# Gathering the two halves of the responsibilities into one set of columns

## The chip, the cores and the metric

One core of one Trainium2 chip runs the whole program. The time is device microseconds of an execution. Three runs of the kernel before gave 694.34, 698.26 and 701.34 us; their median, 698.26 us, is what the change is measured against.

## The reference

The input is 16 images of 256 channels by 1024 positions (32 by 32). Two blocks are applied one after the other, each behind a group norm over 32 groups and each with a residual. The first is an expectation-maximisation attention with 32 bases: a 1x1 convolution, then three rounds of

```
z  = softmax(x_t @ m)                    # responsibilities, 1024 x 32
z_ = z / (EPS + z.sum(axis=1))
m  = xf @ z_                             # the gather: 256 x 32
m  = m / (EPS + norm(m, axis=1))
```

and then `relu(m @ z.T)`, a second 1x1 convolution and a batch norm. The second block is a non-local block without softmax, whose products are arranged so that only 128x128 and 256x256 maps are built for an image.

## The kernel before

The matrix products are made in float16 pairs: a value is held as hi + lo, and a product as hi*hi + hi*lo + lo*hi, accumulated in float32. So each operand is split after it is made, and each product is three matmuls.

Images are worked on in eight pairs, and the work of several pairs overlaps in "slots". Slot t holds the three rounds of pair t, the convolution and second group norm of the images before (names with `a` and `b`), the second block of images still earlier (`p`, `q`), and the first group norm and round-0 logits of pair t+1 (`g`). Slots -1 to 2 are written out, slots 3 to 6 are one loop body run four times, slots 7 to 9 are written out again. In the order of the program each engine has one list of steps per slot, written by hand (`slot` of each engine), and runs it strictly in that order; semaphores that count steps tie the engines together. There is no planner.

A round r of pair t is this chain:

- TensorE `round_logits` (L1248): 128 matmuls of 32 columns into PSUM bank 0.
- VectorE `soft_shift` (L881), ScalarE `exps` (L451), VectorE `soft_prob` (L892), ScalarE `z_hi` (L459), VectorE `soft_lo` (L905): the softmax. `zz` then holds, for each image and each of the 8 tiles of 128 positions, z hi (q = 0) and z lo (q = 1), 32 columns each.
- TensorE `gather` (L1279): 32 matmuls of the transposed x lo with z hi, 32 columns each (L1288); 16 matmuls for the mass, the sums of z over the positions (L1298); then 32 matmuls of the transposed x hi with z hi and z lo side by side, 64 columns each (L1305). This last pass leaves two halves, q = 0 and q = 1, in separate columns of bank 1.
- VectorE `mean_mass` (L913): three small steps that end in `imass`, the scale per basis, and `ratio`; then `mean_v` (L925), which is four steps: a reduction adds the two halves into `vsum` (L928), one multiplication writes v hi in float16 (L932), the same multiplication writes the full v in float32 (L933), and a subtraction gives v lo (L935).
- TensorE `apply_w1` (L1310), VectorE `square_u` (L937), TensorE `square_norms`, ScalarE `rsqrt`, VectorE `normalise` and, but for the last round, `next_bases` on both engines.

Around the gather the order on TensorE differs by round. In round 0 the next steps are a `result` of an earlier image and two `rebuild`s, then `apply_w1`. In round 1 it is `phi_g` (p, 1, 1), then `apply_w1`. In round 2 it is `apply_ww`, `conv2` (b, 1), the first `transpose_z`, `apply_w1`, then the second `transpose_z`, which needs `rec_lo` (b, 3) of VectorE (L992). On VectorE `mean_mass` and `mean_v` stand together; in round 2 a copy of the responsibilities (L1163) stands ahead of them, and behind them come `rec_lo`, `add_x`, `uu_parts`, `group_x1`, `square_u`, `affine_x1` (L866 to L869), and more. ScalarE's `norm_x1` (L535) needs that `affine_x1`, and TensorE's `phi_g` (a, 0, 0) (L1431) needs ScalarE's results behind it.

GpSimd makes the lo halves of x (L430) and of the first block's output (L412), each a subtraction of 1024 columns, and two small powers (L406, L422). On SP the transposes by DMA of the next pair's x (L328) wait for the third gather of this pair (L335), since they overwrite what it reads. ScalarE's `z_hi` of a later round waits for the gather before it (L463).

PSUM bank 0 holds the logits and, while these are not in use, `mass`, `iden`, `vsum`, the full v and the full m. Bank 1 holds v, u, the products for the next bases and the squared norms.

Of the kernel before, what the change touches and what calls it, by code (L numbers as in the profile page):

```python
# [27 lines left out]
ALU = mybir.AluOpType  # L28
ACT = mybir.ActivationFunctionType
AX_X = mybir.AxisListType.X  # L30

P = 128
CT = 2
C = CT * P
N = 1024
NT = N // P
HALF = N // 2
K = 32
PAIR = 2
K2 = PAIR * K  # L40
# [59 lines left out]
def build(nc, x_dram, pack_dram, out_dram):  # L100
    B = x_dram.shape[0]
    with ExitStack() as ctx:  # L102
        def sb(name, shape, dt=F32):
            return ctx.enter_context(nc.sbuf_tensor(name, shape, dt))

        def steps(name, names):
            return Steps(ctx.enter_context(nc.semaphore(name)), names)
# [57 lines left out]
        xth, xtl = (sb(f"xt_{i}", [P, PC, NT, P], F16) for i in "hl")  # L165
        lmax, esum, erec = (sb(i, [P, PAIR, NT]) for i in ("lmax", "esum", "erec"))
        lg, ex, prob = (sb(i, [P, PAIR, NT, K]) for i in ("lg", "ex", "prob"))
        zz = sb("zz", [P, PAIR, NT, 4, K], F16)
        mass, imass, ratio = (sb(i, [P, K2]) for i in ("mass", "imass", "ratio"))
        vh, vl = (sb(f"v_{i}", [P, CT, K2], F16) for i in "hl")  # L170
        u, usq, mf = (sb(i, [P, CT, K2]) for i in ("u", "usq", "mf"))
        tiny = sb("tiny", [P, 1])
        lnn, rsq, ny, nyy, norm, den, iden = (sb(i, [P, K2]) for i in ("lnn", "rsq", "ny", "nyy", "norm", "den", "iden"))
# [25 lines left out]
        ps = ctx.enter_context(nc.psum_tensor("ps", [P, 8, 512], F32))  # L199
# [2 lines left out]
        mass_ps = ps[:, 0, 0:K2]  # L202

        iden_ps = ps[:, 0, K2:2 * K2]
        vsum_ps, vf_ps, m_ps = (ps[:, 0, a:a + CT * K2].rearrange("p (c k) -> p c k", c=CT) for a in (128, 256, 384))
        v_ps = ps[:, 1, 0:2 * CT * K2].rearrange("p (c i q k) -> p c i q k", c=CT, i=PAIR, q=2)
        mp_ps = ps[:, 1, 0:CT * K2].rearrange("p (c k) -> p c k", c=CT)
        bm_ps = ps[:, 1, CT * K2:CT * K2 + K2]
        u_ps = ps[:, 1, 256:256 + CT * K2].rearrange("p (c k) -> p c k", c=CT)
# [22 lines left out]
        def soft_names(r):  # L232
            return [f"max{r}", f"shift{r}0", f"shift{r}1", f"sum{r}0", f"sum{r}1", f"erec{r}", f"prob{r}0", f"prob{r}1",
                    f"zlo{r}0", f"zlo{r}1"]

        def base_names(r):
            return [n + str(r) for n in ("mass", "imass", "ratio", "vsum", "vhi", "v", "vlo", "u0", "u1", "sq", "ny", "nyy",
                                         "norm", "den", "iden", "mhi", "m", "mlo")]

        def next_names(r):  # L240
            return [n + str(r) for n in ("mphi", "bmhi", "mplo", "bmlo")]
# [4 lines left out]
        act_s0 = steps("act_s0", ["exp00", "exp01", "zhi00", "zhi01"])  # L246
        pe_s0 = steps("pe_s0", ["logits0"])
        vec_em = steps("vec_em", base_names(0) + next_names(0) + soft_names(1) + base_names(1) + next_names(1)
                       + soft_names(2) + ["zdup"] + base_names(2) + ["mdup"])
        act_em = steps("act_em", ["ln0", "rsq0", "exp10", "exp11", "zhi10", "zhi11", "ln1", "rsq1",  # L250
                                  "exp20", "exp21", "zhi20", "zhi21", "zt0", "zt1", "ln2", "rsq2", "mt"])
# [436 lines left out]
        def _(dve):  # L688
# [236 lines left out]
            def mean_v(e, r):  # L925

                dve.wait_ge(*pe_em(e, f"v{r}"))
                nc.vector.tensor_reduce(vsum_ps.rearrange("p c (i k) -> p (c i) k", i=PAIR),  # L928
                                        v_ps.rearrange("p c i q k -> p (c i) k q"), AX_X, ALU.add).then_inc(vec_em.sem, 1)
                dve.wait_ge(*vec_em(e, f"vsum{r}"))  # L930
                per_mass = imass[:, :].unsqueeze(1).to_broadcast([P, CT, K2])
                nc.vector.tensor_tensor(vh[:, :, :], vsum_ps, per_mass, ALU.mult).then_inc(vec_em.sem, 1)  # L932
                nc.vector.tensor_tensor(vf_ps, vsum_ps, per_mass, ALU.mult).then_inc(vec_em.sem, 1)  # L933
                dve.wait_ge(*vec_em(e, f"v{r}"))
                nc.vector.tensor_tensor(vl[:, :, :], vf_ps, vh[:, :, :], ALU.subtract).then_inc(vec_em.sem, 1)  # L935

            def square_u(e, r):  # L937
# [120 lines left out]
            def slot(t, em, cv, lp, lq, gn):  # L1058
# [6 lines left out]
                if em:  # L1065
                    mean_mass(t, 0)
                    mean_v(t, 0)
# [42 lines left out]
                if em:  # L1110
                    mean_mass(t, 1)
                    mean_v(t, 1)
# [46 lines left out]
                if em:  # L1159

                    dve.wait_ge(*vec_em(t, "zlo21"))
                    zp = zz[:, :, :, :, :].rearrange("p i t q k -> p (i t) (q k)")
                    nc.vector.tensor_copy(zp[:, :, 2 * K:4 * K], zp[:, :, 0:2 * K]).then_inc(vec_em.sem, 1)  # L1163
                    mean_mass(t, 2)
                    mean_v(t, 2)
# [67 lines left out]
        def _(pe):  # L1233
# [7 lines left out]
            def with_lo(operand, out, terms):  # L1241

                for i, (a, b) in enumerate(terms):
                    p, q = (a[0], b[1]) if operand == RHS else (a[1], b[0])
                    last = nc.tensor.matmul(out, p, q, start=False, stop=i == len(terms) - 1, skip_group_check=True)  # L1245
                return last
# [32 lines left out]
            def gather(e, r):  # L1279

                soft, hi = (vec_em, act_em) if r else (vec_s0, act_s0)
                for i in range(PAIR):
                    if r == 0:
                        pe.wait_ge(xtl_turned[i], (e + 1) * 16)
                    pe.wait_ge(*hi(e, f"zhi{r}{i}"))
                    for tile in range(NT):
                        for ct in range(CT):
                            nc.tensor.matmul(v_ps[:, ct, i, 0, :], xtl[:, CT * i + ct, tile, :], zz[:, i, tile, 0, :],  # L1288
                                             start=i == tile == ct == 0, stop=False, skip_group_check=True)
                if r == 0:  # L1290
                    for i in range(PAIR):
                        pe.wait_ge(xth_turned[i], (e + 1) * 16)
                    pe.wait_ge(*pool_w(0, "ones16"))
                for i in range(PAIR):
                    pe.wait_ge(*soft(e, f"zlo{r}{i}"))
                for tile in range(NT):
                    for q in range(2):
                        last = nc.tensor.matmul(mass_ps, ones16[:, :], zz[:, :, tile, q, :], start=tile == q == 0,  # L1298
                                                stop=tile == NT - 1 and q == 1)
                last.then_inc(pe_em.sem, 1)  # L1300

                for i in range(PAIR):
                    for ct in range(CT):
                        for tile in range(NT):
                            last = nc.tensor.matmul(v_ps[:, ct, i, :, :], xth[:, CT * i + ct, tile, :],  # L1305
                                                    zz[:, i, tile, 0:2, :], start=False, stop=tile == NT - 1,
                                                    skip_group_check=True)
                last.then_inc(pe_em.sem, 1)

            def apply_w1(e, r):  # L1310
# [189 lines left out]
            for out, terms in chunks:  # L1500
                last = with_lo(RHS, out, terms)
            last.then_inc(pe_w.sem, 1)

            def slot(t, em, cv, lp, lq, gn):
                a, b, p, q, g = t * PAIR - 2, t * PAIR - 1, t * PAIR - 3, t * PAIR - 5, t + 1

                if em:
                    gather(t, 0)
# [42 lines left out]
                if em:  # L1551
                    gather(t, 1)
# [40 lines left out]
                if em:  # L1593
                    gather(t, 2)
# [96 lines left out]
```

## Time and profile before

| | kernel before |
|---|---|
| runs | 694.34, 698.26, 701.34 us (median 698.26) |
| the profiled execution | 703.65 us, span 701.8 us |
| TensorE matmul busy | 558.9 us, 80% |
| VectorE busy | 543.7 us, 77% |
| ScalarE busy | 381.2 us, 54% |
| GpSimd busy | 158.9 us, 23% |
| mean granted TensorE clock | 0.905 |

The span runs from the first instruction to the last; the execution's own time is 1.85 us more. Matmuls overlap, so that a matmul's duration is longer than the distance between two of them; the distance is what counts for a stretch of many. The clock is given as a share of 2.4 GHz, and in a given moment it is either 1.0 or 0.5.

The columns are: a window or a start in microseconds from the span's start, then durations; for a group of instructions "x" is their count. A bracket at the end of a line of the timeline is the idle time of that engine just before it and what ended it.

### The profile page before, as it was taken

To read this page: it belongs to the slowest core of one execution; us is meant where nothing else is said; L and a number is where in the kernel's file an instruction comes from. 1 tells how busy PE (TensorE), PEld (TensorE's weight loads), DVE (VectorE), ACT (ScalarE), POOL (GpSimd) and SP (SyncE) were. 2 spreads that over 40 slices of the span, in tenths; PEclk is the share of its full clock that TensorE was granted. 3 is DMA by queue.
4 is the path that set the end of the run, shared out by engine and by line. 5 is a ranking of instruction groups with operands and counts; after the bars stand their busy time and mean duration, and the time that the engine had idled before them with its cause. 6 is when DMAs were issued, how large, how long until landed. Compare 5 with 4: busy or idle time off the path is not lost. (4 is left out here: it accounts for less than half of the span.)

```text
span 701.8 us, 19101 instructions
## 1 busy us (share of the span) xinstructions
PE 558.9 (80%) x7434; PEld 378.6 (54%) x7434; DVE 543.7 (77%) x1489; ACT 381.2 (54%) x612; POOL 158.9 (23%) x99
## 2 busy tenths in 40 slices
PE   0255557788988898878988699876988999889886
PEld 0145445555765665545665466654665667445543
DVE  5667678968899888976898588985899789867632
ACT  4416526753875387635775178643876343555342
POOL 1500400340224021602043020520234020320220
PEclk9985578888999999997999699997999999999999
DMA  6750470390039204930079002860058004111022
GB/s 249 108 193 2 82 220 2 92 270 1 2 126 225 104 2 150 184 154 3 2 206 276 5 2 81 175 228 4 3 160 173 32 2 152 61 61 61 6 84 91
DMA packets 80258, 70.74 MB, mean 101 GB/s; under 512 B 67616, under 2 KB 67616, under 8 KB 80032
## 3 DMA queue, kind: packets, MB, share of 16 engines
q1 hardware_dynamic: 80160, 69.39, 35.2%
q8 instruction: 67, 1.10, 0.7%
q14 instruction: 31, 0.25, 0.1%
HBM read 35.83 MB, written 16.78 MB: 75 GB/s over the span
## 5 line engine op out<-in xcount | busy, mean ns | idle before, releaser
L412 POOL TENSOR_TENSOR x_l<-x,x_h 128x1024 f16<-128x1024 f32 x32 | 68.9, 2154 | 110.7 <-ACT x_h L543 109.4
L430 POOL TENSOR_TENSOR x_l<-xs,x_h 128x1024 f16<-128x1024 f32 (+1 forms) x32 | 69.6, 2189 | 89.6 <-ACT x_h L530 89.6
L1011 DVE SCALAR_TENSOR_TENSOR pg_l<-ps,pg_h 128x512 f16<-128x512 f32 x64 | 43.7, 684 | 37.3 <-ACT pg_h L483 37.2
L535 ACT ACTIVATE x<-x,gshift,gscale 128x1024 f32<-128x1024 f32 x32 | 39.5, 1234 | 57.3 <-DVE gshift L869 57.3
L483 ACT ACTIVATE pg_h<-ps 128x512 f16<-128x512 f32 x64 | 38.0, 594 | 53.9 <-PE ps L1245 52.7
L1239 PE MATMUL ps<-wpg_h,x_h 128*128 128x256 f16 x256 | 63.3, 285 | 0.0
L1239 PE MATMUL ps<-wpg_l,x_h 128*128 128x256 f16 x256 | 62.8, 283 | 0.0
L1288 PE MATMUL ps<-zz,xt_l 128*128 128x32 f16 x768 | 24.8, 182 | 43.8 <-ACT zz L468 25.8
L1239 PE MATMUL ps<-x_h,a_h 128*128 128x512 f16 x128 | 50.1, 392 | 6.4 <-DVE a_h L1034 5.9
L493 ACT ACTIVATE ob<-ps,bias 128x512 f32<-128x512 f32 x32 | 21.9, 683 | 58.5 <-PE ps L1245 56.1
L1239 PE MATMUL ps<-rec_h,w2t_h 128*128 128x512 f16 x128 | 50.8, 397 | 1.1 <-DVE x L1003 0.6
L1239 PE MATMUL ps<-rec_h,w2t_l 128*128 128x512 f16 x128 | 50.5, 394 | 0.0
L1239 PE MATMUL ps<-mp_h,x_h 128*128 128x32 f16 x768 | 42.1, 178 | 10.4 <-ACT x_h L530 8.9
L1239 PE MATMUL ps<-x_l,a_h 128*128 128x512 f16 x128 | 49.8, 389 | 0.0
L406 POOL TENSOR_TENSOR rstd<-gv,minus_half 128x2 f32<-128x2 f32 x16 | 11.1, 696 | 170.0 <-DVE gv L833 170.0
L1288 PEld LDWEIGHTS ps<-zz,xt_l 128*128 128x128 f16 x768 | 22.5, 100 | 49.2 <-ACT zz L468 26.6
L1239 PEld LDWEIGHTS ps<-mp_h,x_h 128*128 128x128 f16 x768 | 40.6, 97 | 15.2 <-ACT x_h L530 9.0
L1003 DVE SCALAR_TENSOR_TENSOR x<-ps,xres 128x512 f32<-128x512 f32 x64 | 43.3, 686 | 1.9 <-PE ps L1245 1.5
L1245 PE MATMUL ps<-wpg_h,x_l 128*128 128x256 f16 x256 | 40.7, 284 | 4.5 <-POOL x_l L412 4.4
L522 ACT ACTIVATE xs<-image,gshift,gscale 128x1024 f32<-128x1024 f32 (+1 forms) x32 | 37.3, 1192 | 11.7 <-DVE gshift L857 11.6
L448 ACT ACTIVATE rec_h<-ps 128x512 f16<-128x512 f32 x64 | 35.4, 589 | 14.3 <-PE ps L1381 14.3
L992 DVE SCALAR_TENSOR_TENSOR rec_l<-ps,rec_h 128x512 f16<-128x512 f32 x64 | 41.6, 682 | 1.3 <-issue 0.8
(229 smaller groups left out, 1557.8 us busy)
## 6 DMA issues: line engine op xcount, KB each, us to landing
image<-x_dram SPq DMA_DIRECT2D x16, 1024.0 KB, 7.0
xres<-x_dram SPq DMA_DIRECT2D x16, 1024.0 KB, 7.4
out_dram<-pack SPq DMA_DIRECT2D x16, 512.0 KB, 6.4
out_dram<-ob SPq DMA_DIRECT2D x16, 512.0 KB, 3.1
pack<-pack_dram SPq DMA_DIRECT2D x1, 1280.0 KB, 11.5
pack<-pack_dram SPq DMA_DIRECT2D x1, 939.0 KB, 4.6
xt_h<-x_h SPq DMA_TRANSPOSE x16, 4.5
xt_l<-x_l SPq DMA_TRANSPOSE x16, 5.2
```

What stands on the lines that cost most here:

```text
L412: nc.gpsimd.tensor_tensor(x1l[:, i, ct, :], x1[:, i, ct, :], x1h[:, i, ct, :], ALU.subtract).then_inc(pool_gn2.sem, 1)
L430: nc.gpsimd.tensor_tensor(xl[:, k, 0:n], xs[:, k, 0:n], xh[:, k, 0:n], ALU.subtract).then_inc(pool_gn1.sem, 1)
L448: nc.scalar.activation(rh[:, ct, h * HALF:(h + 1) * HALF], ps[:, 4 + j % 2, :], ACT.Relu).then_inc(act_cv.sem, 1)
L483: nc.scalar.activation(ph[:, 2 * j:2 * j + 2, :].rearrange("p t c -> p (t c)"), ps[:, 4 + j % 2, :], ACT.Copy, scale=S_PHI / (S_XN * S_W)) ...
L522: nc.scalar.activation(xs[:, k, 0:n], x[:, k, 0:n], ACT.Identity, bias=gshift1[:, k:k + 1], scale=gscale1[:, k:k + 1]).then_inc(act_gn1.se ...
L535: nc.scalar.activation(x1[:, i, ct, :], x1[:, i, ct, :], ACT.Identity, bias=gshift2[:, ct:ct + 1], scale=gscale2[:, ct:ct + 1]).then_inc(a ...
L992: nc.vector.scalar_tensor_tensor(rl[:, ct, h * HALF:(h + 1) * HALF], ps[:, 4 + j % 2, :], 0.0, rh[:, ct, h * HALF:(h + 1) * HALF], ALU.max ...
L1003: nc.vector.scalar_tensor_tensor(x1[:, i, ot, h * HALF:(h + 1) * HALF], ps[:, 2 + j % 2, :], 1.0 / (S_M * S_Z * S_W2), xres[:, CT * i + ot ...
L1011: nc.vector.scalar_tensor_tensor(pl[:, 2 * j:2 * j + 2, :].rearrange("p t c -> p (t c)"), ps[:, 4 + j % 2, :], S_PHI / (S_XN * S_W), ph[:, ...
L1239: nc.tensor.matmul(out, p, q, start=start and i == j == 0, stop=False, skip_group_check=True)
L1245: last = nc.tensor.matmul(out, p, q, start=False, stop=i == len(terms) - 1, skip_group_check=True)
L1288: nc.tensor.matmul(v_ps[:, ct, i, 0, :], xtl[:, CT * i + ct, tile, :], zz[:, i, tile, 0, :], start=i == tile == ct == 0, stop=False, skip_ ...
```

## The change

Two things are changed. In `gather`, the last pass no longer takes z hi and z lo side by side: for each tile one matmul of 32 columns multiplies x hi with z hi and a second one multiplies the same x hi with z lo, and both add into the same 32 columns. The pass is then 64 matmuls of 32 columns where it was 32 of 64. In `mean_v` the reduction is gone: the full v is the product of the accumulated columns with `imass`, v hi is a copy of it in float16, and v lo is the difference as before. The places in PSUM move up, since `vsum` is gone and v is half as wide.

```diff
-        vsum_ps, vf_ps, m_ps = (ps[:, 0, a:a + CT * K2].rearrange("p (c k) -> p c k", c=CT) for a in (128, 256, 384))
-        v_ps = ps[:, 1, 0:2 * CT * K2].rearrange("p (c i q k) -> p c i q k", c=CT, i=PAIR, q=2)
+        vf_ps, m_ps = (ps[:, 0, a:a + CT * K2].rearrange("p (c k) -> p c k", c=CT) for a in (128, 256))
+        v_ps = ps[:, 1, 0:CT * K2].rearrange("p (c i k) -> p c i k", c=CT, i=PAIR)
...
-                nc.vector.tensor_reduce(vsum_ps.rearrange("p c (i k) -> p (c i) k", i=PAIR),
-                                        v_ps.rearrange("p c i q k -> p (c i) k q"), AX_X, ALU.add).then_inc(vec_em.sem, 1)
-                dve.wait_ge(*vec_em(e, f"vsum{r}"))
-                per_mass = imass[:, :].unsqueeze(1).to_broadcast([P, CT, K2])
-                nc.vector.tensor_tensor(vh[:, :, :], vsum_ps, per_mass, ALU.mult).then_inc(vec_em.sem, 1)
-                nc.vector.tensor_tensor(vf_ps, vsum_ps, per_mass, ALU.mult).then_inc(vec_em.sem, 1)
+                nc.vector.tensor_tensor(vf_ps, v_ps.rearrange("p c i k -> p c (i k)"),
+                                        imass[:, :].unsqueeze(1).to_broadcast([P, CT, K2]), ALU.mult).then_inc(vec_em.sem, 1)
                 dve.wait_ge(*vec_em(e, f"v{r}"))
+                nc.vector.tensor_copy(vh[:, :, :], vf_ps).then_inc(vec_em.sem, 1)
+                dve.wait_ge(*vec_em(e, f"vhi{r}"))
                 nc.vector.tensor_tensor(vl[:, :, :], vf_ps, vh[:, :, :], ALU.subtract).then_inc(vec_em.sem, 1)
...
-                            nc.tensor.matmul(v_ps[:, ct, i, 0, :], xtl[:, CT * i + ct, tile, :], zz[:, i, tile, 0, :],
+                            nc.tensor.matmul(v_ps[:, ct, i, :], xtl[:, CT * i + ct, tile, :], zz[:, i, tile, 0, :],
...
-                            last = nc.tensor.matmul(v_ps[:, ct, i, :, :], xth[:, CT * i + ct, tile, :],
-                                                    zz[:, i, tile, 0:2, :], start=False, stop=tile == NT - 1,
-                                                    skip_group_check=True)
+                            for q in range(2):
+                                last = nc.tensor.matmul(v_ps[:, ct, i, :], xth[:, CT * i + ct, tile, :],
+                                                        zz[:, i, tile, q, :], start=False,
+                                                        stop=tile == NT - 1 and q == 1, skip_group_check=True)
```

## Rows read from the trace of the kernel before

**Rows 1.** The page's engine totals: busy us, share, instructions.

```profile
PE 558.9 (80%) x7434; PEld 378.6 (54%) x7434; DVE 543.7 (77%) x1489; ACT 381.2 (54%) x612; POOL 158.9 (23%) x99
```

**Rows 2.** Busy time by stretch (PE, PEld, DVE, ACT, POOL, clock, DMA), slot 5.

```profile
418.70:425.90 7.20, 6.81 (x126) 5.84 (x124) 5.41 (x15) 6.91 (x14) 0.00 (x0) 1.00 0.00 0
441.40:457.40 16.00, 14.88 (x248) 10.66 (x248) 15.37 (x40) 11.33 (x13) 9.53 (x6) 0.89 0.88 147
```

**Rows 3.** Waits in 418.7 to 426.5 us: total us, times, longest.

```profile
DVE u L941 <- PE ps L1245: 0.7, 1, 0.7
```

**Rows 4.** Waits in 441.4 to 457.6 us.

```profile
ACT x L535 <- DVE gshift L869: 3.2, 1, 3.2
```

**Rows 5.** Timeline of TensorE ahead of L1431, slots 3 and 5.

```profile
296.07 0.38 PE L1431 MATMUL ps<-brow,sixteens 64*128 64x512 f16 x1 [1.22 <-ACT lnn L474]
...
457.44 0.38 PE L1431 MATMUL ps<-brow,sixteens 64*128 64x512 f16 x1 [1.12 <-ACT lnn L474]
```

**Rows 6.** Timeline, slot 7, round-2 gather at full clock: weight loads.

```profile
592.07 1.00 PEld L1305 LDWEIGHTS ps<-zz,xt_h 128*128 128x128 f16 x32
```

**Rows 7.** Timeline, round logits of slot 5: first and last of 64 matmuls.

```profile
411.90 0.19 PE L1239 MATMUL ps<-mp_h,x_h 128*128 128x32 f16 x1
...
413.49 0.18 PE L1239 MATMUL ps<-mp_h,x_l 128*128 128x32 f16 x1
```

**Rows 8.** Timeline, slot 0, round-1 gather at half clock: weight loads.

```profile
55.04 0.93 PEld L1288 LDWEIGHTS ps<-zz,xt_l 128*128 128x128 f16 x32 [4.89 <-ACT zz L468]
...
56.70 1.78 PEld L1305 LDWEIGHTS ps<-zz,xt_h 128*128 128x128 f16 x32
```

**Rows 9.** Windows of L1305 alone (PE, PEld, clock): slots 5, 5 and 7.

```profile
418.00:422.00 4.00, 1.10 (x32) 1.00 (x32) 1.00 0.00 0
...
395.00:404.00 9.00, 1.90 (x32) 1.79 (x32) 0.50 0.02 5
...
553.00:557.50 4.50, 1.46 (x32) 1.39 (x32) 0.71 0.02 4
```

**Rows 10.** Timeline of VectorE, slot 5, round 1: the four steps of v.

```profile
421.32 0.43 DVE L928 TENSOR_REDUCE ps<-ps 128x128 f32<-128x256 f32 x1
...
421.78 0.29 DVE L932 TENSOR_TENSOR v_h<-ps,imass 128x128 f16<-128x128 f32 x1
...
421.99 0.29 DVE L933 TENSOR_TENSOR ps<-ps,imass 128x128 f32<-128x128 f32 x1
...
422.31 0.29 DVE L935 TENSOR_TENSOR v_l<-ps,v_h 128x128 f16<-128x128 f32 x1
```

**Rows 11.** VectorE lines over the span: ns shortest, median, longest.

```profile
L978 DVE TENSOR_SCALAR mp_h<-ps x16: 277/281/292, 46.7 to 582.0; 128x128 f16<-128x128 f32 x16
...
L1034 DVE CAST a_h<-tmp_w x16: 416/426/1587, 170.1 to 692.1; 128x512 f16<-128x512 f32 x16
...
L922 DVE TENSOR_SCALAR ratio<-imass x24: 195/196/1291, 38.9 to 593.7; 128x64 f32<-128x64 f32 x24
...
L1163 DVE COPY zz<-zz x8: 417/418/2395, 76.9 to 592.5; 128x1024 f16<-128x1024 f16 x8
```

**Rows 12.** Timeline, slot 0, round 1: TensorE behind the steps of v.

```profile
59.50 0.23 PE L1239 MATMUL ps<-v_h,w1t_h 128*128 128x64 f16 x1 [0.85 <-DVE v_h L932]
```

**Rows 13.** Timeline, slot 5, round 2: VectorE's copy and GpSimd.

```profile
443.15 0.42 DVE L1163 COPY zz<-zz 128x1024 f16<-128x1024 f16 x1
443.16 4.48 POOL L430 TENSOR_TENSOR x_l<-xs,x_h 128x1024 f16<-128x1024 f32 x2 [2.57 <-ACT x_h L530]
```

**Rows 14.** Busy by stretch, slot 5: logits, ahead of the clock's fall, after.

```profile
411.90:415.30 3.40, 3.40 (x101) 2.90 (x102) 2.96 (x7) 3.28 (x7) 2.38 (x2) 1.00 0.02 5
...
439.60:443.00 3.40, 1.66 (x61) 1.63 (x61) 3.22 (x7) 2.10 (x5) 0.98 (x1) 0.99 0.63 251
443.00:446.40 3.40, 3.40 (x33) 2.16 (x30) 3.30 (x8) 3.10 (x4) 3.24 (x2) 0.51 0.30 60
```

**Rows 15.** Timeline of TensorE, head of slot 6: the loop's jump.

```profile
476.42 0.88 PE L1288 MATMUL ps<-zz,xt_l 128*128 128x32 f16 x26 [3.13 <-issue]
```

More of the change, by code:

```diff
@@ L236, in base_names @@
         def base_names(r):
-            return [n + str(r) for n in ("mass", "imass", "ratio", "vsum", "vhi", "v", "vlo", "u0", "u1", "sq", "ny", "nyy",
+            return [n + str(r) for n in ("mass", "imass", "ratio", "v", "vhi", "vlo", "u0", "u1", "sq", "ny", "nyy",
                                          "norm", "den", "iden", "mhi", "m", "mlo")]
```

## The prediction

> **What bounds the kernel now.** The totals show TensorE at 80% and VectorE at 77% [rows 1], which doesn't tell which of them a stretch waits for. So I read two stretches of slot 5, behind its gathers of round 1 and of round 2, by their busy times and then by their waits.
>
> Behind round 1 TensorE works 6.81 of 7.20 us and VectorE 5.41 [rows 2]; VectorE stands idle 0.7 us for TensorE's u [rows 3]. TensorE sets the pace there. Behind round 2 VectorE works 15.37 of 16.00 us [rows 2], while ScalarE waits 3.2 us for VectorE's `gshift` [rows 4] and TensorE, one step further, stands 1.12 us ahead of L1431 for ScalarE [rows 5]. VectorE sets the pace there. The gap at L1431 stands in slots 1 to 6, 1.12 us at the least. So the change, which moves work from VectorE to TensorE, should cost in round 1 and pay in round 2.
>
> **TensorE's part.** The last pass of a gather goes from 32 matmuls of 64 columns to 64 of 32. What one costs is its distance to the next, and that depends on the clock.
>
> At full clock, 32 weight loads at 64 columns span 1.00 us [rows 6]; without one load of 0.10 us, and divided by 31, that is 29.0 ns. For 32 columns the nearest row is the round logits, where 64 matmuls, four in turn into the same columns, start from 411.90 to 413.49 [rows 7]: 1.59 / 63 = 25.2 ns. So adding into the same columns again and again has no price of its own there. 64 x 25.2 = 1.61 us against 32 x 29.0 = 0.93 us: **0.68 us more a gather**. The bounds are 0 (if half the columns took half of 29.0) and 0.77 (26.5 ns, the half clock's distance below); I keep 0.68, since 25.2 is measured on the same shape.
>
> At half clock the weight loads span 0.93 and 1.78 us [rows 8]; without a load of some 0.12 us, 26.5 and 53.5 ns. 64 x 26.5 = 1.70 and 32 x 53.5 = 1.71 us, so **nothing**.
>
> The Trainium skill ("TensorE: Matmul & The Clock Gate", section "Back-to-back issue gap") states one floor of about 25 ns for 1 to 64 columns. By it the old pass would take 32 x 25 = 0.80 us and the change would cost 0.80 us a gather. The trace agrees at 32 columns and not at 64, where it shows 29.0 ns, and the measurement decides.
>
> Which gather runs at which clock is seen in L1305 alone [rows 9]: 1.10 us busy is full clock, 1.90 half, between them mixed. Full: round 1 of slots 2 to 7 (six alike, one shown), round 0 of slot 3, round 2 of slots 3 and 7. Half: round 0 of slots 4 to 6 (three alike, one shown), round 2 of slot 6, and slots 0 to 2 up to round 0 of slot 2. Mixed: round 0 of slot 7 (weight loads over 1.39 us; 1.65 for the new pass, so some 0.3 us more) and round 2 of slots 1, 2, 4, 5 (estimated alike).
>
> **VectorE's part.** In the old `mean_v` the reduction starts at 421.32, v hi is there at 422.07 and v lo at 422.60 [rows 10]: 0.75 and 1.28 us. The new one is a product (0.29, as L933), 0.03 us to the step that needs it (421.99 + 0.29 to 422.31), the copy, 0.03, and the subtraction, 0.29 [rows 10]. The trace has no copy of 128 columns from PSUM to float16; nearest is L978, which scales 128x128 from PSUM to float16 in 0.28 us [rows 11], and I take that. Its bounds are 0.20 (a step of 64 columns, L922) and 0.43 (the cast of 512 columns, L1034) [rows 11]. So v hi takes 0.60 and v lo 0.92 us: **0.15 and 0.36 us sooner**, with the bounds 0 to 0.23 and 0.21 to 0.44. The new wait, of the subtraction for the copy, is VectorE's on itself; it is the second 0.03.
>
> **The sum, by place.**
> - Round 1, slots 2 to 7: TensorE runs from the pass into `phi_g` and `apply_w1`, so 6 x 0.68 = +4.1. v now lands 0.6 to 0.7 us after `ratio`, and VectorE idles ahead of the product. Queued behind it is `square_u`, which waited 0.7 us for TensorE anyway. v hi is ready some 0.5 us later than before, and TensorE comes to `apply_w1` 0.68 later: no new wait, and VectorE's gain is lost.
> - Round 0: slot 3 +0.7, slot 7 +0.3. Slots 4 to 6: 0, without a gain, since TensorE comes to `apply_w1` after v lo.
> - Round 2, slots 1 to 6: `ratio`, ahead of `mean_v`, is held up there, 1.29 us in place of 0.20 [rows 11], so the longer pass is hidden from `mean_v`. VectorE's 0.36 us go on to `gshift`, ScalarE and L1431, and TensorE's 0 to 0.68 us vanish in the gap of 1.12 us: 6 x -0.36 = -2.1. Without that cover the passes would cost 0.68 (slot 3) + 4 x 0.3 = +1.9.
> - Round 2, slot 7: no such gap; between 0 and 0.68, +0.3.
> - The six serial rounds (slot 0, rounds 0 and 1 of slot 1, round 0 of slot 2), at half clock: TensorE idles 0.85 us for v hi [rows 12], so 6 x -0.15 = -0.9. Slot 1's gather of round 2 is among those above.
>
> On other queues: SP's transposes of x wait for the third gather and start up to 0.7 us later. That gather stands at about 442 us [rows 13], and what reads them is the next slot's round 0 at 476 [rows 15]; hidden by 30 us. ScalarE's wait for a gather lies a whole round behind it, and GpSimd has none: nothing. The PSUM places move within their banks: nothing.
>
> Sum: 4.1 + 0.7 + 0.3 - 2.1 + 0.3 - 0.9 = **+2.4 us**. On the profiled execution that makes 703.65 + 2.4 = 706.1 us. That execution is 0.8% above the median of the runs, so for the median I say 698.26 + 2.4 = **700.7 us**. The copy's bounds move this by -0.5 to +0.9, the matmul's upper bound by +0.6, and a distance that fell with the columns by -5.1: 695 to 702.
>
> **The rivals.**
> - *VectorE is the bound everywhere* (the other side, faster). All 24 gathers then give 0.36 us: -8.6, 689.7 us. It is decided in round 1, where it holds if the added 0.68 us fall into time in which TensorE waits for VectorE. For it: 77% busy, and 15.37 of 16.00 us. Against it: VectorE's own wait behind round 1 [rows 3]. 0.12.
> - *TensorE is the bound everywhere.* Every longer pass counts and no gain of VectorE does: 4.1 + 0.7 + 0.3 + 2 x 0.68 + 4 x 0.3 = +7.7, 706.0 us. Against it: the gap at L1431 goes back to VectorE [rows 4, 5]. 0.12.
> - *The clock falls behind round 1.* The new pass is thinner. In slot 5 the clock fell after a stretch in which TensorE worked 1.66 of 3.40 us, and stayed at half for 3.4 us [rows 14]. Six such falls, at 1.7 us lost in each, are +10.2, with the 2.4 us 710.9. Against it: a stretch of the 32-column logits with TensorE at 3.40 of 3.40 us ran at 1.00 [rows 14], and round 1 has no break either. 0.11.
> - *GpSimd holds VectorE up more.* In slot 5 the copy L1163 starts 0.01 us ahead of GpSimd's L430 [rows 13]; once, in slot 2, it was second and took 2.40 us in place of 0.42 [rows 11]. Four such losses more are 4 x 1.98 = +7.9, with the 2.4 us 708.6. The new copy could be held in the same way. Against that: L978, its nearest kin, never went over 292 ns in 16 times, where the cast in SBUF went up to 1587 [rows 11]. 0.07.
> - *The loop's jump costs more.* TensorE stands 3.13 us for nothing visible at the head of slot 6 [rows 15], and its code grows by 64 instructions a gather. One more such stand in slots 4 to 6 is 3 x 3.1 = +9.4, with the 2.4 us 710.1. Against it: the logits, as many instructions as close together, stream without a stand [rows 7]. 0.07.
>
> **The numbers.** The forecast, 700.7 us, has 0.51 of the chance. A change within 1% (691.3 to 705.2 us) can't be told from none in this kernel. Faster by more is the first rival, 0.11 with its spread. Slower by more are the clock (0.11), the loop (0.07), GpSimd (0.05) and a part of the second rival (0.05): 0.28. The rest, 0.61, is the same. The range leaves out the clock and the loop, 0.18, and reaches from the first rival to GpSimd's: 689.7 to 708.6.
>
> **What would show it.** Right: the pass in 64 matmuls about 25 ns apart at full clock and 1.70 us at half; `mean_v` in three steps and 0.92 us; behind round 1 VectorE idle ahead of its product by 0.6 us or so, and TensorE without a gap; behind round 2 VectorE still without a break, and the gap at L1431 shorter. Wrong upwards: half clock behind round 1, L1163 at 2.4 us in most slots, or a further stand at a loop slot's head. Wrong downwards: loop slots that are shorter than before at the same clock, with `apply_w1` of round 1 no later behind its gather's start than now.

## The result, and the profile after

The changed kernel takes **691.37 us** (median of 8 runs, 690.37 to 695.34); the kernel before, on the same chip, 699.59 us (8 runs, 694.34 to 701.86). The ratio is 0.9893, with the interval 0.9862 to 0.9925: 8 us less, where the forecast was 2.4 us more. The profiled execution of after has a span of 689.1 us; that of before has 701.8 us and stands above its own median, so between the two traces 12.7 us are to be placed, 4.5 us more than between the medians.

The engine totals and the instruction queue of after's page (for an engine busy us, share of the span, instructions; for the queue packets, MB, share):

```profile
PE 555.2 (81%) x8202; PEld 381.8 (55%) x8202; DVE 536.7 (78%) x1465; ACT 381.6 (55%) x612; POOL 159.0 (23%) x99
...
q8 instruction: 71, 1.16, 0.7%
```

TensorE has 768 matmuls more and is nevertheless busy 3.7 us less than in [rows 1]; VectorE has 24 instructions less. The parts themselves came out as the prediction sized them. The last pass in after's timeline, at half clock (slot 0) and at full clock (slot 7), to be read against [rows 6, 8]:

```profile
56.48 1.84 PEld L1304 LDWEIGHTS ps<-zz,xt_h 128*128 128x128 f16 x64
...
579.56 1.68 PEld L1304 LDWEIGHTS ps<-zz,xt_h 128*128 128x128 f16 x64
```

Without one load, over 63, that is 25.1 ns a matmul at full clock and 27.3 ns at half. And VectorE in round 1 of slot 5, in place of [rows 10]:

```profile
409.86 0.20 DVE L922 TENSOR_SCALAR ratio<-imass 128x64 f32<-128x64 f32 x1
410.56 0.30 DVE L928 TENSOR_TENSOR ps<-ps,imass 128x128 f32<-128x128 f32 x1 [0.50 <-PE ps L1304]
410.89 0.29 DVE L931 CAST v_h<-ps 128x128 f16<-128x128 f32 x1
411.22 0.29 DVE L933 TENSOR_TENSOR v_l<-ps,v_h 128x128 f16<-128x128 f32 x1
412.64 0.47 DVE L939 SCALAR_TENSOR_TENSOR u<-ratio,b1s,ps 128x64 f32<-128x64 f32 x2 [1.13 <-PE ps L1243]
```

Three steps from 410.56 to 411.51: 0.95 us where 0.92 was said. VectorE idles 0.50 us ahead of the product, and later 1.13 us for u [rows 3: 0.7].

So the gain isn't in the parts. It shows when one walks through the slots and compares the time from one gather's start to the next. Three stretches hold nearly all of it: from the gather of round 0 to that of round 1 in slots 4, 5 and 6. Those stretches in the windows view, before (columns: us, then busy time and count of PE, PEld, DVE, ACT, POOL, then the granted clock, DMA share, GB/s):

```profile
314.91:337.01 22.10, 20.08 (x263) 12.65 (x264) 14.89 (x45) 11.39 (x21) 4.27 (x2) 0.81 0.01 4
395.93:418.75 22.82, 20.11 (x264) 12.66 (x265) 14.88 (x45) 11.39 (x21) 4.28 (x2) 0.79 0.01 4
476.41:498.27 21.86, 19.26 (x264) 12.48 (x265) 14.91 (x45) 11.39 (x21) 4.28 (x2) 0.83 0.01 4
```

and after:

```profile
312.09:331.19 19.10, 18.79 (x295) 12.33 (x296) 14.54 (x44) 11.40 (x21) 4.29 (x2) 0.88 0.01 3
388.88:407.39 18.51, 18.23 (x296) 12.20 (x296) 14.54 (x44) 11.40 (x21) 4.28 (x2) 0.92 0.01 4
465.28:484.56 19.28, 19.00 (x296) 12.38 (x297) 14.54 (x44) 11.40 (x21) 4.28 (x2) 0.87 0.01 3
```

66.78 us have become 56.89: 9.9 of the 12.7 us. TensorE issues 32 matmuls more there and the clock is granted in full for longer. What went away is seen at the head of the slot. In before the row that stands directly behind [rows 15] is

```profile
479.70 0.35 PE L1288 MATMUL ps<-zz,xt_l 128*128 128x32 f16 x6 [2.40 <-issue]
```

and in after the same pass is one row:

```profile
465.28 1.03 PE L1286 MATMUL ps<-zz,xt_l 128*128 128x32 f16 x32 [3.19 <-issue]
```

Before, TensorE stood twice: 3.13 us ahead of the gather [rows 15], and again 2.40 us behind its first 26 matmuls, in the middle of a pass whose operands had all been waited for. After, the first stand is there (3.19 us) and the second is gone. The waits view groups it (total us, times, longest), before and after:

```profile
PE ps L1288 <- issue: 15.7, 6, 3.1
```

```profile
PE ps L1286 <- issue: 8.8, 3, 3.3
```

Six stands have become three. The second ones were 1.84, 2.42 and 2.40 us, 6.7 together; the remaining 3.2 us of the 9.9 go with the clock, which is granted in full for more of each stretch. And in the stretch from 476.4 to 479.7 us of before, which holds the second stand of slot 6, the DMA view shows one packet on the queue of TensorE's instructions (packets, MB, share):

```profile
q8 instruction: 1, 0.02, 2.4%
```

By after's page 1.16 MB / 71 = 16.3 KB is one such packet. The packet alone makes no stand: in after one starts too, 0.46, 0.50 and 1.06 us behind the gather's first matmul in slots 4 to 6 (in before 0.47, 0.49 and 0.50), and the engine runs on. What differs is how much code it still has at that moment. In before it has done with it 0.9 us into the gather (26 matmuls) and goes on 2.2 to 2.8 us behind the packet's start; in after it isn't short of any.

### The profile page after: what moved, and what is told of

It reads as the page before. It is cut to its first block and busy times, and to the rows that moved or that the text cites. A ratio compares the mean times of both kernels' runs of the same rounds, so it can differ in the third digit from the quotient of the medians.

```text
span 689.1 us, 20613 instructions
## 1 busy us (share of the span) xinstructions
PE 555.2 (81%) x8202; PEld 381.8 (55%) x8202; DVE 536.7 (78%) x1465; ACT 381.6 (55%) x612; POOL 159.0 (23%) x99
## 3 DMA queue, kind: packets, MB, share of 16 engines
q8 instruction: 71, 1.16, 0.7%
## 5 line engine op out<-in xcount | busy, mean ns | idle before, releaser
L1237 PE MATMUL ps<-wpg_h,x_h 128*128 128x256 f16 x256 | 61.6, 280 | 0.0
L1237 PE MATMUL ps<-wpg_l,x_h 128*128 128x256 f16 x256 | 60.9, 277 | 0.0
L1304 PE MATMUL ps<-zz,xt_h 128*128 128x32 f16 x1536 | 43.5, 181 | 0.0
L422 POOL TENSOR_TENSOR rstd<-gv,minus_half 128x4 f32<-128x4 f32 x8 | 8.1, 1010 | 149.8 <-DVE gv L833 149.8
```

What stands on the lines that cost most here:

```text
L1237: nc.tensor.matmul(out, p, q, start=start and i == j == 0, stop=False, skip_group_check=True)
L1304: last = nc.tensor.matmul(v_ps[:, ct, i, :], xth[:, CT * i + ct, tile, :], zz[:, i, tile, q, :], start=False, stop=tile == NT - 1 and q == ...
```

## The experiments

**The theory**: TensorE's code comes in blocks of 16.3 KB; behind the loop's backward jump (slots 4 to 6) the engine stands for the block that it jumps to, and a second time where the next block begins, if that is close behind. A block is 256 instructions: the two kernels without a jump (below) show 59 and 65 packets on that queue, 6 more for 768 matmuls and as many weight loads more. The change puts 9 gathers x 64 = 576 instructions, 64 over two whole blocks, ahead of the loop. The block's edge, 26 matmuls or 52 instructions behind the gather's start in before, would then lie ahead of it, and the next one some 120 matmuls into the slot, which after reaches 5.1 to 5.9 us behind the gather's start (both places are estimates from these counts); by then the packet has long come. **The rivals**: the new pass itself did it (its shape, or VectorE's shorter chain), or the difference is a matter of the clock alone.

**The code moved, without the change.** `pad32_before` is the kernel before with 32 matmuls of one column (with their weight loads 64 instructions) ahead of TensorE's first work:

```
+            pe.wait_ge(*pool_w(0, "ones16"))
+            for _ in range(32):
+                nc.tensor.matmul(ps[:, 5, 0:1], ones16[:, :], ones16[:, 0:1], start=True, stop=True)
```

> The kernel before, with 32 matmuls of one column (64 more TensorE instructions) ahead of TensorE's first work, in time in which it idles. Layout theory (the gain is the second stand of TensorE at the head of slots 4 to 6, 1.84, 2.42 and 2.40 us before and absent after, because the change puts 576 instructions ahead of the loop and so moves the loop's body within the blocks in which instructions are fetched): 64 is what 576 leaves over whole blocks of 256, so the stands go here too, and the clock comes back sooner: 690 to 694 us, ratio to before 0.985 to 0.993. Steps theory (the shorter chain on VectorE brought the gain): ratio 0.998 to 1.002, the stands stay. Clock theory (the thinner matmuls keep the clock up): ratio 0.998 to 1.002.

Measured: 689.84 us, ratio 0.9873 (0.9834 to 0.9911). Work that computes nothing brings as much as the change, and the three stretches from round 0 to round 1 take 57.01 us together (56.89 in after), with the old pass in them. The head of slot 6 in its timeline:

```profile
468.37 1.03 PE L1288 MATMUL ps<-zz,xt_l 128*128 128x32 f16 x32 [2.88 <-issue]
```

**The change, with the code moved back.** `pad96_after` is the changed kernel with 96 such matmuls (192 instructions; 576 + 192 = 768 = 3 x 256):

> The changed kernel with 96 such matmuls (192 instructions) ahead of TensorE's first work, so that 576 + 192 = 768, three blocks of 256, stand more ahead of the loop than before, and the loop's body lies where it lay before. Layout theory: the second stands of 1.8 to 2.4 us in slots 4 to 6 are back, ratio to before 0.997 to 1.006. Steps theory and clock theory: ratio 0.987 to 0.992 as for the change itself, no second stands.

Measured: 697.53 us (12 runs), ratio 0.9993 (0.9965 to 1.0021). The gain is gone, and the second stand is back, behind the same 26 matmuls:

```profile
470.56 0.87 PE L1286 MATMUL ps<-zz,xt_l 128*128 128x32 f16 x26 [3.19 <-issue]
473.69 0.34 PE L1286 MATMUL ps<-zz,xt_l 128*128 128x32 f16 x6 [2.26 <-issue]
```

**One whole block, and an eighth of one.** `pad128_before` has 128 such matmuls (256 instructions), `pad16_before` 16 (32 instructions), both in the kernel before.

> The kernel before with 128 one-column matmuls (256 instructions of TensorE) ahead of its first work, so that every later instruction lies one whole fetched block of 16,384 bytes further. Theory that the place of the loop in the fetched blocks decides: the second stands of 1.8 to 2.4 us behind 26 matmuls of slots 4 to 6 stay where they were, and the ratio to the kernel before is 0.998 to 1.002. Rival, that any work put ahead of TensorE's start helps (whatever its length): about 0.987, as with 32 such matmuls.

> The kernel before with 16 one-column matmuls (32 instructions) ahead of TensorE's first work, one look. Theory of place: the second stand of slots 4 to 6 moves with the code, to 32 instructions earlier in the slot, so 10 matmuls instead of 26 come ahead of it, and it is some 0.4 us longer (16 matmuls of 27 ns less were run while the block came), or it falls together with the first stand. Rival, that a certain matmul is held up by data: the stand stays behind 26 matmuls.

Measured: 698.74 us, ratio 0.9997 (0.9962 to 1.0033), and 698.07 us in a single execution. Slot 6 of the first, then of the second:

```profile
472.18 0.87 PE L1288 MATMUL ps<-zz,xt_l 128*128 128x32 f16 x26 [2.25 <-issue]
474.90 0.34 PE L1288 MATMUL ps<-zz,xt_l 128*128 128x32 f16 x6 [1.85 <-issue]
```

```profile
474.12 0.45 PE L1288 MATMUL ps<-zz,xt_l 128*128 128x32 f16 x10 [2.87 <-issue]
476.80 0.75 PE L1288 MATMUL ps<-zz,xt_l 128*128 128x32 f16 x22 [2.23 <-issue]
```

256 instructions change nothing; 32 move the stand by exactly 16 matmuls, from behind the 26th to behind the 10th; with 64 it is gone. So the place of the code decides, and moving it by 256 instructions changes nothing. That the second stand would grow by 0.4 us isn't shown: over slots 4 to 6 of `pad16_before` it is 2.62, 2.35 and 2.23 us, 2.40 on average, where before, `pad96_after` and `pad128_before` have 1.84 to 2.42 us, 2.13 on average. In all twelve the engine goes on 2.2 to 2.8 us behind the start of the packet.

**No jump at all.** The loop of TensorE alone is written out, in the kernel before and in the changed one; the other engines keep theirs (the edit in short):

```
-            with eng.Fori(3, pairs - 1) as t:
+            for t in range(3, pairs - 1):
                 slot(t, em=True, cv=True, lp=True, lq=True, gn=True)
```

> The kernel before with TensorE's loop alone written out, four slots one after the other, the other engines still looping. Layout theory: without a jump neither stand is left in slots 4 to 6: 3 x (3.0 + 2.2) = 15.6 us and some of the half clock, so 676 to 686 us, ratio 0.968 to 0.982. Steps theory: the same, as this kernel has the old steps; what tells is the distance to the next kernel.

> The changed kernel with TensorE's loop alone written out. Layout theory: where no loop lies in any block, the change shows what it costs by itself: from 2 us faster to 4 us slower than the kernel before written out. Steps theory: 7 to 9 us faster than that one. Clock theory: 5 us or more faster than that one, with a mean granted clock that is higher by 0.01 or more.

Measured: 683.56 us, ratio 0.9791 (0.9751 to 0.9832), and 680.30 us, 0.9736 (0.9694 to 0.9777); once more, on other chips, 683.41 us (0.9808, 0.9773 to 0.9843) and 680.72 us (0.9754, 0.9728 to 0.9780).

> The changed kernel with TensorE's loop written out, run once more beside the two below: about 680.3 us, a ratio of 0.974 to the kernel before.

> The kernel before with TensorE's loop written out, once more, so that the two below stand beside it on one chip: 683.6 us, a ratio of 0.979 to the kernel before.

Both stands are gone; the gather of slot 6 in the written-out changed kernel follows without a break:

```profile
458.73 1.01 PE L1290 MATMUL ps<-zz,xt_l 128*128 128x32 f16 x32
```

Pairs in which TensorE's code lies alike thus say what **the change itself** is worth: with the second stands in both, 0.9993 to 1; without them in both, 0.9893 to 0.9873; without any jump, 0.9736 to 0.9791 and 0.9754 to 0.9808, some 3 us (11 executions from 677.04 to 682.58 us against 12 from 681.68 to 687.16). With the loop it is no more than can be measured; without it, it pays. Two things limit this: VectorE's code lies elsewhere with the change than without it in every one of these pairs (see the next experiment), and the profiled executions place the 3 us only in part, since the spans of the second pair differ by no more than 0.3 us.

**TensorE's part alone.** `fourstep_unroll` is the written-out changed kernel with four VectorE steps again, a copy of the summed columns standing where the reduction stood (in short):

```
-                nc.vector.tensor_tensor(vf_ps, v_ps..., imass..., ALU.mult)
-                nc.vector.tensor_copy(vh[:, :, :], vf_ps)
+                nc.vector.tensor_copy(vsum_ps, v_ps...)
+                nc.vector.tensor_tensor(vh[:, :, :], vsum_ps, per_mass, ALU.mult)
+                nc.vector.tensor_tensor(vf_ps, vsum_ps, per_mass, ALU.mult)
```

> The changed kernel with TensorE's loop written out and four VectorE steps again in mean_v (a copy of the 128 summed columns to PSUM, v hi from it, v full from it, v lo): TensorE's part of the change alone. By the 0.29 us of the copy and of each step in the trace of after, v hi comes as before this edit and v lo 0.29 us later. Theory that VectorE's shorter chain pays in the third rounds of slots 1 to 6 alone (where VectorE is never idle): 6 x 0.29 = 1.7 us more, a ratio of 0.976 to 0.977 to the kernel before (about 682). Rival, that VectorE's shortening is worth the whole difference of the two written-out kernels: +3.3 us, 683.6. Rival, that TensorE bounds everywhere: no change, 680.3.

> The changed kernel with TensorE's loop written out and four VectorE steps, once more. Its profiled execution was 3.3 us longer than that of the three-step form, its median 7.7 us. Theory that TensorE's wider last pass costs what the prediction's sum says (0.68 us in rounds 1 of slots 2 to 7 and some 1.3 us elsewhere, less what v gains here, 0.2 us in third rounds and serial ones): +3 to +4 us to the written-out kernel before, 686.5 to 687.5. Rival, that the first median was right in full: 688.4. Rival, that the profiled execution was typical: 685 to 686, about +2.

Measured: 688.41 us (0.9870, 0.9847 to 0.9893), and on another chip 686.01 us (0.9845, 0.9812 to 0.9878), where the written-out kernel before took 683.41. All three expected values of the first were too low; the second falls to its rival of 685 to 686. The runs of this one kernel differ by 2.4 us between the two chips, those of the kernel before by 1.9 us (698.29 and 696.4). Of the 7.7 us to the three-step form (680.72 us, same chip as the first) the profiled spans show 3.3 (684.1 and 680.8 us); the one execution is the quickest of its six and the other the slowest of its five, and where the rest lies stays open. Both medians say that the narrow pass alone costs (2.6 us at the least) and that the step less on VectorE gives back more than that. By the traces of the second run and of the written-out kernel before TensorE's term holds: from the gather of round 1 to that of round 2, slots 2 to 7 each take 0.66 or 0.67 us more (0.68 was said).

What VectorE gives back there, in slots 3 to 6, is 0.25 to 0.27 us, and it isn't v. TensorE comes to `apply_w1` 4.59 us behind the gather's start in both forms. It is a stand of VectorE's own, with nothing waited for, which the kernels with four steps have ahead of L884 and those with three have not. In VectorE's timeline of before and of after, slot 5:

```profile
434.57 0.17 DVE L823 SCALAR_TENSOR_TENSOR mv<-st,ms 128x8 f32<-128x8 f32 x1
434.93 0.69 DVE L884 TENSOR_REDUCE lmax<-ps 128x16 f32<-128x512 f32 x1 [0.20 <-issue]
```

```profile
423.88 0.17 DVE L823 SCALAR_TENSOR_TENSOR mv<-st,ms 128x8 f32<-128x8 f32 x1
423.97 0.69 DVE L884 TENSOR_REDUCE lmax<-ps 128x16 f32<-128x512 f32 x1
```

0.36 us have become 0.09. Before has four more such stands, of 0.2 us, ahead of L992; after has four of 0.17 us ahead of L817 instead, one behind the third gather of each of slots 3 to 6; and `twoprod_after` below, which also has three steps but one wait less, shows none. That this too goes by the place of VectorE's code is likely, since it changes with what is put in or taken out; it wasn't tried.

**v hi sooner.** `twoprod_unroll` and, with the loop kept, `twoprod_after` take v hi as a second product from v's columns, so that no step waits for v full before v lo:

```
-                dve.wait_ge(*vec_em(e, f"v{r}"))
-                nc.vector.tensor_copy(vh[:, :, :], vf_ps)
+                nc.vector.tensor_tensor(vh[:, :, :], v_sum, per_mass, ALU.mult)
```

> The changed kernel with TensorE's loop written out and v hi taken as a second product from v's columns, so that VectorE does not wait for v full between them: by the gap of about 0.04 us between two dependent steps in the trace of after, v hi and v lo come up to 0.1 us sooner. Theory that this chain stands on the path in the third rounds and in the first and last slots: 12 x 0.1 = 1.2 us less, about 679 us (a ratio of 0.972). Rival, no change: 680.3.

> The changed kernel, its loop kept, with v hi taken as a second product from v's columns. As beside the written-out kernels, 1 to 2 us less than the changed kernel: 689.5 to 690.5, a ratio of 0.987 to 0.988 to the kernel before. Rival, no change: 0.989.

Measured: 678.94 us, ratio 0.9723 (0.9697 to 0.9749), where the copy's form, on the same chip, took 680.72; with the loop 688.70 us, ratio 0.9888 (0.9854 to 0.9921), which doesn't differ from 0.9893: there the rival of no change holds. The steps in slot 5, round 1, of the first:

```profile
403.85 0.30 DVE L934 TENSOR_TENSOR ps<-ps,imass 128x128 f32<-128x128 f32 x1 [0.51 <-PE ps L1308]
404.06 0.28 DVE L935 TENSOR_TENSOR v_h<-ps,imass 128x128 f16<-128x128 f32 x1
404.37 0.29 DVE L937 TENSOR_TENSOR v_l<-ps,v_h 128x128 f16<-128x128 f32 x1
```

v hi is there after 0.49 us in place of 0.62. The 1.8 us lie at the edge of the intervals; the form has the lowest time of all that were run, 2.8% below the kernel before.

## Why the prediction missed

- **What failed is the sum's silence on the code's place.** Its rival "the loop's jump costs more" saw the stand [rows 15] and the 64 instructions a gather, and reckoned upwards alone, a further stand in slots 4 to 6; the sum itself put the jump at nothing. The step was sound in kind and wrong in sign. There already was a further stand, in the very next row of the view, and adding code could take it away as well as add one. The group's "x26" of a pass of 32 matmuls says that the pass is cut in two. 9.9 us of the 12.7 between the traces lie there, 6.7 of them as stands. The logits, cited against the rival because they stream [rows 7], lie 16 us behind the slot's first matmul and said nothing of it. That 691.37 us lies inside the stated range all the same is luck: the range's lower end came from the first rival, whose mechanism didn't occur.
- **TensorE's part, 0.68 us a gather at full clock and 0 at half: right.** 25.1 ns against 29.0 [rows 6] are 0.68 us, and the written-out kernels show 0.66. At half clock it is 0.04 us more (27.3 ns; the prediction's 26.5 would be 26.1 with the load of 0.12 us that it takes off). The floor of about 25 ns for 1 to 64 columns of the Trainium skill ("TensorE: Matmul & The Clock Gate", section "Back-to-back issue gap"), by which it would be 0.80 us, is met at 32 columns and not at 64.
- **VectorE's part: right in size** (0.95 us for 0.92, the copy 0.29 for 0.28). The copy's bounds were summed too narrowly: they reach both the third rounds and the serial ones, which makes -1.0 to +1.8 us where -0.5 to +0.9 was said. Nothing came to hang on it.
- **The place of the terms: round 1 in part.** +4.1 us was said for slots 2 to 7. Measured +0.66 in slots 2 and 7 and +0.39 or +0.40 in slots 3 to 6, 2.9 together: the term is right, and VectorE's vanished stand of 0.2 us, which wasn't in the sum, takes the rest. TensorE came to `apply_w1` without a new wait, as said.
- **Round 0 of slots 3 and 7:** +0.28 and +0.29 where 0.7 and 0.3 were said.
- **Round 2 and the serial rounds.** From round 2 to the next slot, slots 1 to 6 gave 4.0 us where 2.1 were said; but two of the six, 1.70 and 1.62 us, hold a change of the clock, and the other four give 0.03 to 0.33. In the second written-out pair it is 0.25 to 0.30 in four of the six: -0.36 was a little too large. The gap ahead of L1430 was to shrink; it did so in slot 3 alone, from 1.22 to 0.80 us, and in slot 5 it did not:

```profile
446.16 0.38 PE L1430 MATMUL ps<-brow,sixteens 64*128 64x512 f16 x1 [1.13 <-ACT lnn L474]
```

  1.12 in [rows 5]. There the windows view of after shows the clock at 1.00 where [rows 2] has 0.89; TensorE's quicker work ahead of the gap can hide a shorter chain on VectorE, but that wasn't shown apart. The rest of the front, up to round 1 of slot 2, gave 2.1 us where 0.9 were said, and the tail behind round 2 of slot 7 0.1 us less where 0.3 more were said.
- **Round 0 of slots 4 to 6 "without a gain"** held only while the stands were there. In the written-out kernels VectorE sets the pace in that place: TensorE idles for v hi in round 0 of slot 5, before and after,

```profile
391.69 0.20 PE L1243 MATMUL ps<-v_h,w1t_h 128*128 128x64 f16 x1 [1.80 <-DVE v_h L936]
```

```profile
390.35 0.20 PE L1241 MATMUL ps<-v_h,w1t_h 128*128 128x64 f16 x1 [0.90 <-DVE v_h L935]
```

  and those stretches are 0.5 to 0.7 us shorter with the change (0.6 to 0.9 in the first pair). But it isn't the chain of v alone that is late there. VectorE's loop was kept, and VectorE has a stand of its own behind its jump, ahead of the first step of `mean_mass`. The waits view of the second written-out kernel before has it in all three slots; in slot 5 of the changed one it is as long, put down to a pass that had ended 1.01 us sooner:

```profile
DVE mass L921 <- issue: 6.7, 3, 2.3
```

```profile
388.72 0.23 DVE L921 TENSOR_SCALAR mass<-ps 128x64 f32<-128x64 f32 x1 [2.15 <-PE ps L1308]
```

  In both kernels `ratio` starts 4.9 to 5.0 us behind the gather in slots 4 to 6, and 2.5 us behind it in slot 3, which no jump leads to. So what the change pays there it pays behind VectorE's jump, which TensorE's stands had covered; that it is the jump is read from the place of the stands. Writing out VectorE's loop as well, which would tell, wasn't tried.
- **The other rivals.** VectorE as the bound everywhere gave the right size of gain, 689.7 us, by a mechanism that the traces exclude (round 1 grew). TensorE everywhere, half clock behind round 1 and GpSimd's hold on VectorE didn't come: round 1 of slot 5 runs at 1.00, and the copy of the responsibilities took 2.40 us once, in slot 2, as before.

By its own terms the change at equal place is worth about nothing with the loop, -0.5 us (0.9993) or +1.4 us (0.9893 to 0.9873), each uncertain by 2 us or more, beside the +2.4 of the sum; the place of the code made it -8.

## What to carry to other kernels

Before an edit that adds or removes instructions on an engine with a loop, read the rows behind the backward jump: a stand with nothing waited for, and above all one that cuts a run of like instructions in two, is code that isn't there yet, and any edit ahead of it moves it. Measure such an edit against a kernel of equal place (some dummy instructions, or the loop written out), or its own worth can't be told. An engine whose jump is taken away can bring out another's: VectorE's stand behind its own jump showed once TensorE's was gone. Here moving the code was worth 1.3%, and writing TensorE's loop out 2%, more than the edit; with that and v hi as a second product the kernel takes 678.94 us.

## What the runs showed of the hardware

Behind the jump TensorE stood 2.25 to 3.36 us, and 1.84 to 2.62 us more at a block's edge that lies 10 or 26 matmuls behind it; with the code 64 instructions further on, nothing more, and moving it by 256 is moving it by nothing. The Trainium skill ("Runtime: NRT & Kernel Launch", section "Instruction fetch mechanics") states blocks of 16 KiB, or 256 instructions, and that a taken branch whose target isn't in the two blocks at hand stalls the engine until the target's block is fetched. Both agree with the traces here: 16.3 KB a packet, 6 packets for 1536 instructions, and in each of the three slots of before that a jump leads to a packet that starts 2.6 to 3.1 us ahead of the gather's first matmul. The same section of the Trainium skill says that the crossing of a block's edge is mostly hidden. That holds in the written-out kernels, whose waits views have no such stand of TensorE, but right behind a jump the edge cost 1.84 to 2.62 us.

A second stand also goes with a lower clock. Over slots 4 to 6 the granted clock between the gathers of rounds 0 and 1 was 0.79 to 0.83 in before and 0.82 to 0.86 in `pad96_after`, which have two stands; 0.87 to 0.92 in after and 0.85 to 0.92 in `pad32_before`, which have one; and in the written-out kernel before 1.00 in five of six stretches of its two profiled executions and 0.94 in the sixth. So the second stands, 2.2 us on average (6.7 / 3), took 3.3 us each from the slot (9.9 / 3, and by `pad32_before`, without the change, 9.8 / 3).

VectorE, too, stood behind its jump, 2.2 to 2.3 us in slots 4 to 6 of the second run of the written-out kernel before. With TensorE's loop kept it has longer to wait there for TensorE anyway, 6.39 us in slot 5 of before:

```profile
400.61 0.23 DVE L917 TENSOR_SCALAR mass<-ps 128x64 f32<-128x64 f32 x1 [6.39 <-PE ps L1298]
```
